# Gate and up projections by a seven-product block scheme on whole numbers in float16

## What was changed

For each block the weights form a 2 x 2 array of parts (gate or up, first or second 1024 inputs) and the tokens another (first or second 1024 inputs, first or second 512 tokens). The eight products of parts become seven, each of 8 matmuls of 128x128 by 128x512, of which four take a sum or difference of weight parts and four one of token parts. The values are whole numbers, held in float16. The token sums are made once (`own_sums`), four weight sums per block on VectorE (`s1_sum` to `s4_sum`). Products that go into more than one result add to a PSUM bank that ScalarE has copied to SBUF in between (`p1s`, `p7s`, `qsn`), and VectorE adds the copies to the last partial sums. The running maximum and minimum become an absolute value on ScalarE and one maximum on VectorE. Four more weight tiles are summed by VectorE during attention and four fewer by ScalarE in this stage; the weight ring has two slots, not three, and the first steps of the output projection use other banks and are split into halves.

```diff
-NF, NU, NV, NS = 4, 8, 83, 35
+NF, NU, NV, NS = 4, 8, 87, 35
...
-    tw = at("tw", [128, 3, 2, FD, 128], BF16, 158)
-    twi = at("twi", [128, 3, 2, FD * 128], I16, 158)
+    tw = at("tw", [128, 2, 2, FD, 128], F16, 158)
+    twi = at("twi", [128, 2, 2, FD * 128], I16, 158)
+    ws = at("ws", [128, 4, 8, 128], F16, 174)
...
+            if st < FH:
+                e.wait_ge(m1, st + 1)
+                if st >= 2:
+                    e.wait_ge(c11_v, st - 1)
+                e.activation(out=p1s[:, st % 2, :], in_=banks[6 + st % 2], func=AF.Identity).then_inc(s1_s, 1)
+                e.wait_ge(m7, st + 1)
+                if st >= 1:
+                    e.wait_ge(c22_v, st)
+                e.activation(out=p7s[:], in_=banks[4 + st % 2], func=AF.Identity).then_inc(s7_s, 1)
...
+            if st < FH:
+                e.wait_ge(m6, st + 1)
+                if st >= 1:
+                    e.wait_ge(c21_v, st)
+                e.activation(out=qsn[:], in_=banks[6 + st % 2], func=AF.Identity).then_inc(sq_s, 1)
...
+        def s3_sum(n):
+            e.wait_ge(tg_v, n + 1)
+            e.wait_ge(tu_v, n + 1)
+            if n >= 1:
+                e.wait_ge(m7, n)
+            e.tensor_tensor(out=ws[:, 2, :, :], in0=gate_w(n, 0), in1=up_w(n, 0), op=ALU.subtract).then_inc(ws3_v, 1)
...
+        def gate_first(n):
+            e.wait_ge(m2, n + 1)
+            e.wait_ge(s1_s, n + 1)
+            if n >= 2:
+                e.wait_ge(hm_v, n - 1)
+            e.tensor_tensor(out=gs[:, n % 2, 0:512], in0=banks[n % 2], in1=p1s[:, n % 2, :], op=ALU.add
+                            ).then_inc(c11_v, 1)
...
+        for st in range(FH + 1):
+            if st == FH:
+                e.wait_ge(p_g, NG)
+                e.reduce_sum(out=acc3[:, 2:3], in_=accTw[:, 2, :], axis=AX).then_inc(sd_v, 1)
+            if st >= 1:
+                up_second(st - 1)
+            if 1 <= st < FH:
+                s1_sum(st)
+            if 2 <= st + 1 < FH:
+                clip_up(st + 1)
+            if st >= 1:
+                gate_first(st - 1)
+                up_first(st - 1)
+                gate_scale(st - 1, 0)
+            if st + 1 < FH:
+                s3_sum(st + 1)
+            if st >= 1:
+                gate_scale(st - 1, 1)
             if st >= 2:
...
+                largest(st - 2)
+            if 1 <= st < FH:
+                s4_sum(st)
+            if st + 1 < FH:
+                s2_sum(st + 1)
+            if st >= 1:
+                hidden(st - 1)
+            if st + 2 < FH:
+                clip_gate(st + 2)
+        largest(FH - 1)
...
+        def product(bank_no, weights, tokens, start, done):
+            for fc in range(8):
+                mm = e.matmul(out=banks[bank_no], lhsT=weights[:, fc, :], rhs=tokens[:, :, fc, :],
+                              start=(start and fc == 0), stop=(fc == 7), skip_group_check=True)
+            mm.then_inc(done, 1)
...
+        def prod6(n):
+            e.wait_ge(ws2_v, n + 1)
+            e.wait_ge(s1_s, n + 1)
+            product(6 + n % 2, ws[:, 1, :, :], tsum[:, 1, :, :, :], False, m6)
...
         for n in range(FH):
...
+            prod1(n)
+            prod7(n)
+            if n >= 1:
+                prod3(n - 1)
+            else:
+                fill_mm(("o", HN - 1, 0), 3, 0, 4)
+            prod6(n)
+            prod2(n)
+            prod4(n)
+            prod5(n)
```

More of the change, by code:

```diff
@@ L206, in build_nc @@
     gt_s, ut_s, tg_v, tu_v = sem("gt_s"), sem("ut_s"), sem("tg_v"), sem("tu_v")
-    g_mm, u_mm, gs_v, si_s, h_v, hm_v = (sem("g_mm"), sem("u_mm"), sem("gs_v"), sem("si_s"),
-                                         sem("h_v"), sem("hm_v"))
+    m1, m2, m3, m4, m5, m6, m7 = tuple(sem("m%d" % i) for i in range(1, 8))
+    ws1_v, ws2_v, ws3_v, ws4_v, ts_v = sem("ws1_v"), sem("ws2_v"), sem("ws3_v"), sem("ws4_v"), sem("ts_v")
+    s1_s, s7_s, sq_s, c11_v, c21_v, c22_v = (sem("s1_s"), sem("s7_s"), sem("sq_s"), sem("c11_v"),
+                                             sem("c21_v"), sem("c22_v"))
+    gs_v, si_s, h_v, ha_s, hm_v = sem("gs_v"), sem("si_s"), sem("h_v"), sem("ha_s"), sem("hm_v")
     hs_o = (sem("hs_o0"), sem("hs_o1"))
@@ L233, in hq, with gate_w, up_w, own @@
         return hqs[part][:, n - first, :]
+    def gate_w(n, k):
+        return tw[:, n % 2, 0, 8 * k:8 * k + 8, :]
+    def up_w(n, k):
+        return tw[:, n % 2, 1, 8 * k:8 * k + 8, :]
+    def own(half, k):
+        return xqfm[:, 4 * half:4 * half + 4, 8 * k:8 * k + 8, :]
     def hqint(n):
@@ L270, in sync_prog @@
                     ).then_inc(xqf_in, 16)
+        e.wait_ge(kv_ev, LAST_FILL)
         for n in range(FH):
@@ L379, in pool_prog @@
         e.wait_ge(pv_mm, NKC * HN)
[L380 to L385, removed]
         for j in range(2):
             e.dma_start(out=sgb[:, j, :], in_=scale_blocks[G_FIRST + j]).then_inc(pg_in[j], 16)
[L388 to L392, removed]
+        for n in range(1, FH + 1):
+            if n + 1 < NG:
+                e.wait_ge(p_g, n)
+                e.dma_start(out=sgb[:, (n + 1) % 2, :], in_=scale_blocks[G_FIRST + n + 1]).then_inc(pg_in[(n + 1) % 2], 16)
+            if n == NG + 2:
+                e.wait_ge(p_g, NG)
+                for oc in range(4):
+                    e.dma_start(out=wob[:, oc, :, :].rearrange("p f c -> p (f c)"), in_=wo_d[oc]).then_inc(wo_in[oc], 16)
+            e.wait_ge(h_v, n)
+            if n % 2 == 0 and n <= FH - 4:
+                s = (n // 2 - 1) % 2
+                e.dma_start(out=hs_d[n // 2 - 1], in_=hst[:, 2 * s:2 * s + 2, :].rearrange("p a c -> p (a c)")
                             ).then_inc(hs_o[s], 16)
-            if 4 <= n < NG + 2:
-                e.wait_ge(p_g, n - 3)
-                e.dma_start(out=sgb[:, n % 2, :], in_=scale_blocks[G_FIRST + n - 2]).then_inc(pg_in[n % 2], 16)
+        e.wait_ge(hm_v, FH)
+        for oc in range(4, 6):
+            e.dma_start(out=wob[:, oc, :, :].rearrange("p f c -> p (f c)"), in_=wo_d[oc]).then_inc(wo_in[oc], 16)
         for oc in range(FD):
@@ L480, in act_prog, with h_abs @@
         e.wait_ge(pv_mm, NKC * HN)
[L481 to L486, removed]
+        def h_abs(n):
+            e.wait_ge(h_v, n + 1)
+            e.activation(out=gs[:, n % 2, :], in_=hst[:, n % 4, :], func=AF.Abs).then_inc(ha_s, 1)
@@ new lines, in act_prog @@
+        for st in range(FH + 1):
+            if st >= 2:
+                h_abs(st - 2)
+            if st < FH:
+                e.wait_ge(m1, st + 1)
+                if st >= 2:
+                    e.wait_ge(c11_v, st - 1)
[4 more added lines that the diff above has]
+                e.activation(out=p7s[:], in_=banks[4 + st % 2], func=AF.Identity).then_inc(s7_s, 1)
+            if 1 <= st < NG + 1:
+                n = st - 1
+                abs_full(G_FIRST + n, sgb[:, n % 2, :], pg_in[n % 2], 16 * (n // 2 + 1), p_g)
+            if st >= 1:
+                n = st - 1
+                e.wait_ge(gs_v, 2 * n + 2)
+                e.activation(out=gs[:, n % 2, :], in_=gs[:, n % 2, :], func=AF.Silu).then_inc(si_s, 1)
+            if st < FH:
[4 more added lines that the diff above has]
+            if st + 2 < FH:
+                n = st + 2
+                e.wait_ge(gw_in[n % 2], 16 * (n // 2 + 1))
+                e.wait_ge(m2, n - 1)
+                e.wait_ge(ws4_v, n - 1)
+                e.activation(out=twi[:, n % 2, 0, :], in_=gst[:, n % 2, :], func=AF.Identity, scale=thr[:, 0:1]
@@ L487, in act_prog @@
                              ).then_inc(gt_s, 1)
-                e.wait_ge(uw_in[st % 2], 16 * (st // 2 + 1))
-                e.activation(out=twi[:, st % 3, 1, :], in_=ust[:, st % 2, :], func=AF.Identity, scale=thr[:, 1:2]
+                e.wait_ge(uw_in[n % 2], 16 * (n // 2 + 1))
+                e.wait_ge(m4, n - 1)
+                e.wait_ge(ws1_v, n - 1)
+                e.activation(out=twi[:, n % 2, 1, :], in_=ust[:, n % 2, :], func=AF.Identity, scale=thr[:, 1:2]
                              ).then_inc(ut_s, 1)
[L491 to L494, removed]
@@ L660, in tern_first, with clip_gate, clip_up @@
                             scalar1=-1.0, scalar2=1.0, op0=ALU.max, op1=ALU.min).then_inc((tg_v, tu_v)[gu], 1)
+        def clip_gate(n):
+            e.wait_ge(gt_s, n - 1)
+            e.tensor_scalar(out=tw[:, n % 2, 0, :, :].rearrange("p f c -> p (f c)"), in0=twi[:, n % 2, 0, :],
+                            scalar1=-1.0, scalar2=1.0, op0=ALU.max, op1=ALU.min).then_inc(tg_v, 1)
+        def clip_up(n):
+            e.wait_ge(ut_s, n - 1)
+            e.tensor_scalar(out=tw[:, n % 2, 1, :, :].rearrange("p f c -> p (f c)"), in0=twi[:, n % 2, 1, :],
+                            scalar1=-1.0, scalar2=1.0, op0=ALU.max, op1=ALU.min).then_inc(tu_v, 1)
@@ new lines, in s3_sum, with s2_sum @@
+        def s3_sum(n):
[4 more added lines that the diff above has]
+            e.tensor_tensor(out=ws[:, 2, :, :], in0=gate_w(n, 0), in1=up_w(n, 0), op=ALU.subtract).then_inc(ws3_v, 1)
+        def s2_sum(n):
```

(194 more changed lines are left out.)

29 lines of the change are left out of this document (15 added, 14 removed).

## The program it belongs to

```python
def _weight_quant(w):
    scale = jnp.clip(jnp.mean(jnp.abs(w)), EPS, None)
    wq = jnp.clip(jnp.round(w / scale), -1.0, 1.0) * scale
def _act_quant(x):
    scale = 127.0 / jnp.clip(jnp.max(jnp.abs(x), axis=-1, keepdims=True), EPS, None)
    xq = jnp.clip(jnp.round(x * scale), -128.0, 127.0) / scale
def _bitlinear(x, w):
    return jnp.einsum('...i,oi->...o', _act_quant(x), _weight_quant(w))
...
xn = _layernorm(x, axis=-1)                    # x: (2, 4096, 2048)
gate = _bitlinear(xn, w_gate)                  # 2048 -> 8192
up = _bitlinear(xn, w_up)                      # 2048 -> 8192
ffn = _bitlinear(jax.nn.silu(gate) * up, w_down)
return x + attention(xn) + ffn                 # causal, 16 heads of 128, low-rank q and kv
```

## The kernel as it stood

| what | value |
|---|---|
| time, median of 3 runs | 2408.66 us (2408.53 to 2795.81) |
| profiled execution, span of the slowest core (core 2) | 2431.0 us |
| spans of all cores in it | 2392.5 to 2431.0 us |
| PE busy | 2336.6 us, 96% |
| DVE busy | 1243.7 us, 51% |
| ACT busy | 1166.3 us, 48% |
| matmuls of the gate and up stage (L1100) | 4096, 886.0 us busy, no idle before them |
| chain that ended last | PE 80%, of it L1100 36% |
| mean DMA rate | 237 GB/s |

### Profiler output for the unedited kernel

One profiled execution on the slowest core, in us unless ns is written; L12 is line 12 of the kernel. 1 busy time (PEld: TensorE's weight loads), 2 busy tenths in 40 slices (PEclk: granted clock), 3 DMA queues, 4 the chain that ended last, 5 costly groups with the idle time before them and its releaser, 6 DMA issues.

```text
span 2431.0 us, 41168 instructions; the slowest of 8 cores (2392.5 to 2431.0 us)
## 1 busy us (share of the span) xinstructions
PE 2336.6 (96%) x14556; PEld 1215.1 (50%) x14556; DVE 1243.7 (51%) x1668; ACT 1166.3 (48%) x1343; POOL 120.9 (5%) x227
## 2 busy tenths in 40 slices
PE   4999899999999998999999999999998999999998
PEld 2554444677777775444444444444443444444443
DVE  6883522788888874444444444444435454322222
ACT  3763311577777775445444454444542255332220
POOL 0000110000000000000000000000000100000000
PEclk9999888999999999999999999999999999999999
DMA  9875785688888837976777767777644977875551
GB/s 279 279 205 112 187 188 159 225 283 276 274 281 274 278 106 215 306 276 246 280 271 264 273 245 279 272 265 271 246 187 147 266 258 296 273 261 195 203 196 70
DMA packets 88707, 575.27 MB, mean 237 GB/s; under 512 B 10114, under 2 KB 10114, under 8 KB 25538
## 3 DMA queue, kind: packets, MB, share of 16 engines
q1 hardware_dynamic: 57490, 391.47, 46.6%
q0 software_dynamic: 31024, 181.16, 23.7%
HBM read 551.62 MB, written 48.23 MB: 247 GB/s over the span
## 4 chain that ended last, share of the span: by engine, by line
PE 80%; DMA 9%; DVE 6%; issue 3%; ACT 2%; SPq 0%; DVEq 0%; ACTq 0%; POOL 0%; POOLq 0%
PE pp L1100 36%; PE pp L1158 13%; PE pp L948 7%; PE pp L979 4%; PE pp L983 4%; PE pp L920 4%; PE pp L1043 3%; PE pp L1017 3%; DMA aos<-aob 2%; DMA hpair<-hs 2%; DMA xr<-xk 2%; DVE accTw L609 2%; PE pp L1113 1%; PE pp L1167 1%; DMA ust<-wut 1%
## 5 line engine op out<-in xcount | busy, mean ns | idle before, releaser
L1100 PE MATMUL pp<-xqfm,tw 128*128 128x512 bf16 x4096 | 886.0, 380 | 0.0
L1100 PEld LDWEIGHTS pp<-xqfm,tw 128*128 128x128 bf16 x4096 | 401.1, 98 | 484.0 <-issue 2.1
L474 ACT ACTIVATE ptile<-pp 128x512 bf16<-128x512 f32 (+3 forms) x576 | 313.3, 561 | 158.3 <-PE pp L1014 79.5
L742 DVE TENSOR_TENSOR hst<-pp,gs 128x1024 f32<-128x1024 f32 x64 | 78.4, 1224 | 351.9 <-PE pp L1100 346.6
L1043 PE MATMUL pp<-vg,ptile 128*128 128x129 bf16 x2112 | 213.8, 220 | 0.3 <-ACT ptile L474 0.2
L486 ACT ACTIVATE twi<-gst,thr 128x2048 int16<-128x2048 f32 x62 | 124.1, 2002 | 165.3 <-PE pp L1100 149.9
L494 ACT ACTIVATE gs<-gs 128x1024 f32<-128x1024 f32 x64 | 67.6, 1056 | 278.5 <-DVE gs L735 278.5
L609 DVE TENSOR_REDUCE accTw<-svr 128x1 f32<-128x1024 f32 x166 | 200.8, 1210 | 0.0
L507 ACT ACTIVATE td2i<-dst,thr 128x2048 int16<-128x2048 f32 x48 | 96.1, 2002 | 210.2 <-PE pp L1158 164.9
L1043 PEld LDWEIGHTS pp<-vg,ptile 128*128 128x128 bf16 x2112 | 151.8, 98 | 62.1 <-issue 5.5
L979 PE MATMUL pp<-ckv,wukv 128*128 128x512 bf16 x576 | 169.5, 383 | 6.4 <-DVE kg L616 5.4
(11 more groups left out here) (171 smaller groups left out, 2616.7 us busy)
## 6 DMA issues: line engine op xcount, KB each, us to landing
gst<-wgt SPq DMA_DIRECT2D x64, 1024.0 KB, 7.9
ust<-wut SPq DMA_DIRECT2D x64, 1024.0 KB, 10.7
dst<-wdt SPq DMA_DIRECT2D x64, 1024.0 KB, 5.8
sgb<-wdt POOLq DMA_DIRECT2D x62, 1024.0 KB, 11.0
svr<-wgt SPq DMA_DIRECT2D x52, 1024.0 KB, 7.5
xr<-xk SPq DMA_DIRECT2D x36, 1024.0 KB, 8.6
ssr<-wut POOLq DMA_DIRECT2D x33, 1024.0 KB, 7.8
svr<-wut SPq DMA_DIRECT2D x31, 1024.0 KB, 7.0
```

Of the source, the lines that this page charges most:

```text
L474: e.activation(out=ptile[:, n % 4, q0:512], in_=banks[3 + n % 3][:, q0:512], func=AF.Exp, scale=SCALE, bias=EXPB).then_inc(ex_s, 1)
L1100: mm = e.matmul(out=banks[b0 + half], lhsT=tw[:, n % 3, gu, fc, :], rhs=xqfm[:, 4 * half:4 * half + 4, fc, :], start=(fc == 0), stop=(fc = ...
```

## Forecast, written ahead of the run

TensorE was taken to bound the gate and up stage: 2408.7 - 111 for removed matmuls + 5 for waits and banks + 3 for token and first weight sums = 2306 us, range 2292 to 2342.

## Measured

New time over old: 0.9547, so faster.

| what | before | after |
|---|---|---|
| time, median | 2408.60 us | 2303.72 us |
| ratio, 95% interval | | 0.9547, 0.9512 to 0.9582 |
| span of the slowest core in the profile | 2431.0 us (core 2) | 2299.1 us (core 6) |
| span of core 0 | 2394.4 us | 2285.5 us |
| VectorE, ScalarE busy, us of 300 in the stage, core 0 | 132.4, 147.7 | 228.9, 236.2 |

The kernel became 105 us faster by the medians. One of the four executions of each kernel (2795.81 us before, 2402.22 us after) fell in a slower state of the chip, and the ratio and its interval leave these out. The interval allows a gain of 101 to 118 us.

What follows compares the result with a forecast made beforehand.

Steps and rivals of the forecast that it cites:

- new costs: Gate and up stage: 5 us for waits and banks inside blocks plus 3 us for token and first weight sums.
- TensorE bounds the stage: Gate and up stage: PE busy throughout, so removing 512 matmuls of 0.217 us saves 111 us; block falls to 12.2 us.
- The added work of VectorE and ScalarE fits into a block of TensorE's: Per 12.2 us block: ScalarE 9.6 us; VectorE 11.9, or about 9.4 if float16 sums run at twice the rate.
- The strongest way to the other side: Gate and up blocks: VectorE and PE take turns, block 14.2 us, time 2430 us; slower overall was given chance 0.03.
- The slack of 2 to 5 us: Within a block: each copy and weight sum ready 2 to 5 us before its product, tightest the last weight sum.
- Seven waits per block and one bank for eight matmuls in a row: Inside gate and up blocks: seven waits instead of two, and bank reuse, cost 0 to 20 us, likeliest 5.
- Token sums and first weight sums: Last attention head and before block 1: VectorE's sums cost 0 to 8 us, likeliest 3.
- The end stays as it is: End of the gate and up stage: PE's idling of 8 us in 60 stays about the same.
- DMA has slack: Gate and up stage: DMA moves 304 GB/s at a share of about 0.80, with two slots of slack.
- the small terms: Around the main gain: 5 us for waits and banks, 3 us for first sums, no change at the stage's end.

## Afterwards

### Why the prediction was right

The cause of the gain is that TensorE, which is busy for all of the gate and up stage, issues 56 matmuls per block of 128 hidden rows and not 64: the stage became 110.6 us shorter. The forecast was 2306 us, a gain of 111 us less 8 us of new costs; measured were 2303.72 us and a ratio of 0.9547 (0.9512 to 0.9582).

- **TensorE bounds the stage, so 512 matmuls of 0.217 us are worth 111 us.** Right. On core 0 the stage's products took 110.6 us less. With the eighth product put back into the changed kernel, the stage grew by 110.6 us and the time to 2410.65 us; with only two of 16 input chunks left out of the old kernel, the time was 2303.53 us, as with the whole change, and on the two cores where no matmul took over 380 ns the stage took 773.8 us against the changed kernel's 773.7. Float16 in the old kernel left it at a ratio of 0.9973 (0.9926 to 1.002).
- **The added work of VectorE and ScalarE fits into a block of TensorE's.** Right, and well sized. VectorE was put at 9.4 us per block if float16 sums go at twice the float32 rate: 228.9 us busy of 300 are 9.2 us per 12.09 us block. ScalarE was put at 9.6: 236.2 of 300 are 9.5. A sum of 128x1024 in float16 took 0.69 us against 1.22 in float32. The Trainium skill (VectorE: DVE Perf Modes, "What auto-detection actually checks") says the double rate needs 16-bit tensors with a step of one; the runs agree, with 0.69 us at step one and 1.37 us at step two.
- **The strongest way to the other side: sums at 1.22 us, VectorE at 11.9 us a block and taking turns with TensorE, 2430 us.** It doesn't hold even under its own condition. With the sums slowed to 1.37 us VectorE was busy for 97% of a stretch of 300 us, 11.7 us a block, TensorE for all of it, and the ratio was 0.9545 (0.9507 to 0.9582). The inputs of each product are ready early enough. The slack of 2 to 5 us was right for ScalarE's copies (2.5 to 4.3 us in one block); for the weight sums it was too low, they are ready 7.7 us early and more. So the tightest is not a weight sum at the block's start, as the prediction had it, but the addition that frees the third product's bank, 2.3 us ahead. The danger is real once VectorE's work is longer than the block: with sums of 4.73 us VectorE was busy for 597.5 of 600 us, a block took 25.0 us and the kernel 3120.08 us.
- **Seven waits per block and one bank for eight matmuls in a row: 5 us.** Too much; it was 0. Blocks follow at 12.09 us, which is 56 times the 0.216 us between two matmuls of the kernel before on the same core.
- **Token sums and first weight sums: 3 us.** Too little; the stage starts 5.9 us later on core 0, and 7.6 us later counted from the start of attention, of which 4.9 are one wait. VectorE makes the four token sums (2.29 us each, not the 4.9 allowed as a bound) ahead of the diagonal that TensorE needs in the middle of the last head. With those sums moved behind the diagonal that wait fell to 0.8 us, and the way from attention's first score matmul to the first product from 519.5 us and more to 514.2 us and less on cores 0 to 3; the time's interval is too wide to show it. What was missed is the order: most of the price was in what stood behind the sums in VectorE's program.
- **The end stays as it is.** Nearly: it gave 4.2 us on core 0 and 1.2 to 5.3 us over all cores. TensorE no longer waits 4.7 us for the sum of the down weights' scale, which is now made before the last block's results; the output projection's longest wait for VectorE to empty its banks grew from 3.8 to 7.3 us. All waits behind the stage together fell from 17.5 to 15.1 us on core 0; where the other 1.8 us come from isn't known.
- **DMA has slack.** The rate forecast, 304 GB/s, came out as 305. The share did not come out: 0.80 was forecast from 0.70 on core 2, where it became 0.85, and core 0 went from 0.75 to 0.88, so the share rose by more than the rate. TensorE was busy throughout, so DMA bounded nothing.

Of the small terms none was right: on core 0 they came out 5 us lower, 3 us higher and 4 us lower than the 5, 3 and 0 forecast, 6 us too much in all, so that core 0 gained 108.9 us where 103 were forecast. That the median (105 us gained) fell within 3 us of the forecast is luck, since the interval of the gain, 101 to 118 us, is wider than all of these terms; the 111 us are not luck. The range of 2292 to 2342 us isn't the sum of the terms either: their own lowest and highest values give 2298 to 2326. The 6 to 8 us at the stage's start are not settled by a timed run; they rest on the traces.

### What to carry to other kernels

When one engine is busy for all of a stage, work taken from it can be worth its full time, here 110.6 us for 512 matmuls of 0.216. The condition is that every other engine's busy time per block, old plus new, stays below the new block, and that no product has to wait for its inputs. Sum the busy times from the rows before building, here 9.2 and 9.5 us under 12.1. With the weight sums ready over 7 us ahead VectorE could be 97% full and the stage grew by 0.5 us only; an order that makes them later wasn't tried. Look for what a new block of work stands in front of in its engine's program, above all where another engine needs a small result in mid-stage, and keep the double rate of 16-bit sums by running them at step one.

### What the runs showed of the hardware

- The same float16 sum of 128x1024 took 0.69 us at step one, 1.37 us at step two and 4.73 us with a step of 128 elements (256 bytes, in runs of eight elements) in both inputs and the output. The last is 4.6 ns per element, over three times the price of step two; only losing the double rate had been expected. The Trainium skill (SBUF — State Buffer, Specifications (TRN2), the row on cachelines) says that each move to a new 16-byte line pays a penalty; the three times agree in direction, and no run separates this cause from others.
- In the run with sums of 4.73 us, a stretch in which TensorE was busy for 390 of 600 us ran at a mean granted clock of 0.81, and its matmuls had mean durations, group by group, of up to 537 ns and not 379.
- Eight matmuls in a row into one PSUM bank follow one another at 0.216 us, as fast as the alternating banks of the kernel before.
